# First feed-forward block of a two-layer AdaLN program: another order for VectorE's splits and key copies, five transfers of repeated weights instead of three, and the last row tiles of x1 turned behind a projection tile

## The edit

SyncE sends the repeated weights in five parts: two, two and four steps' worth for the first half, then four and four for the second, these last two each ahead of a pair of a key store and a key load. VectorE's order at the start becomes: two weighings, then a split and two key copies, twice, then the third weighing; the first half's residual goes ahead of the key copy of step 7. TensorE turns row tiles 0 and 1 after step 14's weight blocks, 2 and 3 after step 15, and 4 to 7 after the first projection tile; the first weight block of that chunk goes behind the second projection tile.

```diff
@@ -200,7 +200,7 @@
         he_ok = sem("he_ok")
         lah_ok, lal_ok, rw_ok, ah_ok, al_ok = (sem(n) for n in ("lah_ok", "lal_ok", "rw_ok", "ah_ok", "al_ok"))
         rwl_ok, lgf_done, lgf_cp, zh_ok, zl_ok = (sem(n) for n in ("rwl_ok", "lgf_done", "lgf_cp", "zh_ok", "zl_ok"))
-        bth_ok, cw_out, cw_in = sem("bth_ok"), sem("cw_out"), [sem(f"cw_in{i}") for i in range(3)]
+        bth_ok, cw_out, cw_in = sem("bth_ok"), sem("cw_out"), [sem(f"cw_in{i}") for i in range(5)]
         eh_ok, el_ok, ex_done, bw_done, ql_ok = sem("eh_ok"), sem("el_ok"), sem("ex_done"), sem("bw_done"), sem("ql_ok")
         ha_done, ha_cp, ob_done, ob_cp, out_done = (sem(n) for n in ("ha_done", "ha_cp", "ob_done", "ob_cp", "out_done"))
 
@@ -272,7 +272,7 @@
             return range(NJ) if half else (2, 3, 0, 1)
 
         def turned_bank(t):
-            return bank((4, 5, 0, 1, 4, 5, 6, 7)[t])
+            return bank((0, 1, 4, 5, 4, 5, 6, 7)[t])
 
         def hidden_ring(m, low):
             return rounded(M_ZR + (m % 2) * 1024 + low * 512)
@@ -364,15 +364,18 @@
                                  dap(cwT, (2 * first + e) * TOK + half * 512, [[0, R0], [2 * TOK, n], [1, 512]])).then_inc(cw_in[k], 16)
 
             repeat_weights(0, M_, M_U, 0, 2, 0)
-            repeat_weights(1, M_, M_U, 2, 6, 0)
+            repeat_weights(1, M_, M_U, 2, 2, 0)
+            repeat_weights(2, M_, M_U, 4, 4, 0)
             for half in range(2):
                 key_store(0, half)
                 key_load(1, half)
-            repeat_weights(2, A_, A_Z1, 0, 8, 1)
-            with sp.Fori(1, 3) as i:
-                for half in range(2):
-                    key_store(i, half)
-                    key_load(i + 1, half)
+            for half in range(2):
+                repeat_weights(3 + half, A_, A_Z1, half * 4, 4, 1)
+                key_store(1, half)
+                key_load(2, half)
+            for half in range(2):
+                key_store(2, half)
+                key_load(3, half)
 
             def queries(b, par, first=False):
                 if not first:
@@ -838,6 +841,11 @@
                 last.then_inc(tp_done, 1)
 
 
+            def turn_rows(t):
+                for j in range(NJ):
+                    last = tp(turned_bank(t)[:, j * P:(j + 1) * P], v(x1T, j * TOK + t * P, [1, P]))
+                last.then_inc(r_done, 1)
+
             for m in range(E0):
                 if m == E0 // 2:
                     for j in (2, 3):
@@ -854,25 +862,24 @@
                 if m == 14:
                     weight_job(0, 2, 272, 1, 1)
                     weight_job(0, 3, 272, 2, 2)
-
-            def turn_rows(t):
-                for j in range(NJ):
-                    last = tp(turned_bank(t)[:, j * P:(j + 1) * P], v(x1T, j * TOK + t * P, [1, P]))
-                last.then_inc(r_done, 1)
+                    pe.wait_ge(tp_act, 24)
+                    pe.wait_ge(tp_dve, 24)
+                    turn_rows(0)
+                    turn_rows(1)
 
             pe.wait_ge(wj_act, 4)
             pe.wait_ge(wj_dve, 4)
-            pe.wait_ge(tp_act, 24)
-            pe.wait_ge(tp_dve, 24)
-            for t in range(4):
-                turn_rows(t)
-            pe.wait_ge(x1_ok, 8)
-            for t in range(4, NT):
-                if t < 6:
-                    pe.wait_ge(r_cp, t - 3)
-                turn_rows(t)
-
-            pe.wait_ge(r_cp, 4)
+            turn_rows(2)
+            turn_rows(3)
+
+            def late_rows():
+                pe.wait_ge(x1_ok, 8)
+                for t in range(4, NT):
+                    if t < 6:
+                        pe.wait_ge(r_cp, t - 1)
+                    turn_rows(t)
+
+            pe.wait_ge(r_cp, 2)
             pe.wait_ge(xl_ok, 4)
 
             def turn(s, g, first):
@@ -908,10 +915,13 @@
                         last = mm(bank(t % 4), xl, wh, False, j == NJ - 1)
                     last.then_inc(pj_done, 1)
                     if known and c == 0 and t == 0:
+                        late_rows()
+                    if known and c == 0 and t == 1:
                         pe.wait_ge(r_cp, NT)
+                        weight_job(next_slot(c)[1], 0, next_slot(c)[2], base, base)
                     if not known or 0 <= s - 3 < NROT:
                         turn(s - 3, (t + 1) % 2, known and s < 5)
-                    if t < 4 and not (known and c == NCH - 1):
+                    if t < 4 and not (known and (c == NCH - 1 or (c == 0 and t == 0))):
                         after_wo = not known or 1 <= c <= 8
                         if t == 0 and after_wo:
                             weight_job(next_slot(c)[1], t, next_slot(c)[2], act=base)
@@ -1712,7 +1722,7 @@
             dve.wait_ge(rh_cp, 2)
             def weigh_hidden(m):
 
-                k = 0 if m < 2 else 1 if m < 8 else 2
+                k = 0 if m < 2 else 1 if m < 4 else 2 if m < 8 else m // 4 + 1
                 dve.wait_ge(cw_in[k], 32)
                 if m >= 4:
                     dve.wait_ge(eh_ok, m - 3)
@@ -1767,18 +1777,20 @@
                 tt(to(2), rp(4), wh, ALU.mult)
                 link(tt(to(3), rp(2), wl, ALU.mult))
 
-            for m in range(3):
+            for m in range(2):
                 weigh_hidden(m)
-            split_expert(0)
-            split_expert(1)
-            for q in range(4):
-                stage_keys(q)
+            for m in range(2):
+                split_expert(m)
+                stage_keys(2 * m)
+                stage_keys(2 * m + 1)
+            weigh_hidden(2)
             for m in range(E0 // 2):
                 weigh_hidden(m + 3)
                 split_expert(m + 2)
+                if m == 7:
+                    add_residual(0)
                 if m >= 2:
                     stage_keys(m + 2)
-            add_residual(0)
             tables(0, wq)
             tables(1, wk)
 
```

## The computation

```python
x = x + _L0_ffn_ref(_L0_cond_ref(x, ...), base_w, base_b, A, B, router_w)
x = x + _L1_ffn_ref(_L1_cond_ref(x, Wq, Wk, Wv, Wo, ..., k_cache, v_cache, ...), gate_w, lora_A, lora_B)

def _L0_ffn_ref(x, base_w, base_b, A, B, router_w):
    base_out = jnp.einsum('bsi,oi->bso', x, base_w) + base_b
    res_hidden = jnp.einsum('bsi,ri->bsr', x, A)
    logits = jnp.einsum('bsi,ei->bse', x, router_w)
    topw, topi = jax.lax.top_k(jax.nn.softmax(logits, axis=-1), 2)
    topw = topw / (jnp.sum(topw, axis=-1, keepdims=True) + 1e-06)
    combine = jnp.sum(jax.nn.one_hot(topi, 16) * topw[..., None], axis=-2)
    delta = jnp.einsum('bse,bsr,eor->bso', combine, res_hidden, B)
    return base_out + delta * 0.5

def _L1_cond_ref(x, Wq, Wk, Wv, Wo, q_norm_w, k_norm_w, k_cache, v_cache, block_table, cache_seqlens):
    q, k, v = x @ Wq.T, x @ Wk.T, x @ Wv.T        # heads of 128, root-mean-square norm and rotation of q and k
    kc = k_cache[block_table]                     # cached keys, gathered by page
    ...
```

## Baseline

| | |
|---|---|
| median of three executions | 1400.9 us (1399.77 to 1402.15) |
| the profiled execution: its own time / its span | 1399.45 us / 1397.6 us |
| TensorE matmuls busy | 1349.7 us, 97% of the span |
| VectorE / ScalarE / GpSimd busy | 67% / 68% / 43% |
| DMA moved | 299.35 MB, mean 214 GB/s |
| chain that ended last | PE 60%, issue 27%, POOL 7%, DVE 3% |

### Its profile

The page is one execution under the profiler, slowest core; times in us unless marked ns, Lnnn a source line. Parts: engine busy times, 40 slices in busy tenths (PEclk is TensorE's granted clock), DMA queues, the critical chain, the costliest instruction groups (busy, mean ns, idle before and its releaser), DMA issues.

```text
span 1397.6 us, 31186 instructions
## 1 busy us (share of the span) xinstructions
PE 1349.7 (97%) x8789; PEld 1210.6 (87%) x8789; DVE 940.2 (67%) x2781; ACT 952.4 (68%) x2768; POOL 599.5 (43%) x680
## 2 busy tenths in 40 slices
PE   4998799999999999999999999999999999999999
PEld 3875678888888887999999999999999998888876
DVE  6425456777667843888888888888888885333344
ACT  3112229999999964888998989899899885232331
POOL 3100002333333367867777777777777730000000
PEclk8899999999999999999999999999999999999999
DMA  6715864556564458888888888888898884354201
GB/s 189 275 40 146 248 210 164 184 161 212 170 192 139 155 180 289 293 292 281 272 293 294 308 291 284 286 286 287 304 301 294 278 277 140 90 172 131 102 1 61
DMA packets 233321, 299.35 MB, mean 214 GB/s; under 512 B 29130, under 2 KB 167946, under 8 KB 233266
## 3 DMA queue, kind: packets, MB, share of 16 engines
q1 hardware_dynamic: 202066, 193.93, 42.6%
q0 software_dynamic: 31200, 104.73, 22.6%
HBM read 236.59 MB, written 62.01 MB: 214 GB/s over the span
## 4 chain that ended last, share of the span: by engine, by line
PE 60%; issue 27%; POOL 7%; DVE 3%; DMA 1%; ACT 1%; POOLq 0%; SPq 0%; ACTq 0%; DVEq 0%
PE PS L656 51%; PE PS L653 9%; POOL x1T L586 4%; POOL A_ L608 2%; DVE R_ L1532 1%; DVE A_ L1529 1%; DMA M_<-in_L_cond_v_cache,idc 1%; DVE A_ L1532 1%; ACT R_ L1161 0%; DVE A_ L1535 0%; DMA A_<-in_L_cond_log_dt 0%; POOL M_ L630 0%; DVE M_ L1535 0%; POOL A_ L619 0%; DVE M_ L1532 0%
## 5 line engine op out<-in xcount | busy, mean ns | idle before, releaser
L656 PE MATMUL PS<-R_ 128*128 128x512 f32 (+2 forms) x3112 | 770.4, 391 | 2.2 <-DVE R_ L1532 1.8
L656 PEld LDWEIGHTS PS<-R_ 128*128 128x128 f32 (+1 forms) x3112 | 557.0, 188 | 94.8 <-issue 5.2
L1161 ACT ACTIVATE M_<-PS 128x512 f32<-128x512 f32 (+1 forms) x487 | 269.3, 554 | 136.6 <-PE PS L653 68.9
L1532 DVE TENSOR_TENSOR R_<-A_,R_ 128x416 fp32r<-128x416 f32 (+1 forms) x344 | 229.5, 669 | 170.4 <-ACT R_ L1161 168.2
L1161 ACT ACTIVATE R_<-A_ 128x416 fp32r<-128x416 f32 (+1 forms) x344 | 202.4, 598 | 163.1 <-PE PS L656 151.6
L653 PE MATMUL PS<-cst,M_ 128*128 128x128 f32 x1632 | 258.3, 280 | 20.8 <-DMA M_<-in_L_cond_k_cache 6.0
L608 POOL DMA_INDIRECT A_<-scratch_kT,idc x212 | 221.2, 1043 | 59.8 <-issue 55.5
L586 POOL TENSOR_TENSOR x1T<-x1T 128x512 f32<-128x512 f32 x80 | 103.1, 1289 | 309.9 <-DVE x1T L1532 309.8
L653 PEld LDWEIGHTS PS<-cst,M_ 128*128 128x128 f32 x1632 | 197.5, 145 | 32.0 <-issue 10.5
L656 PE MATMUL PS<-M_ 128*128 128x128 f32 (+1 forms) x1344 | 197.1, 290 | 3.9 <-DVE x1T L1529 1.9
L656 PE MATMUL PS<-M_,A_ 128*128 128x128 f32 (+3 forms) x1536 | 198.8, 275 | 0.0
(11 more groups left out here) (107 smaller groups left out, 1066.0 us busy)
## 6 DMA issues: line engine op xcount, KB each, us to landing
A_<-scratch_kT SPq DMA_DIRECT2D x300, 128.0 KB
scratch_qT<-M_ SPq DMA_DIRECT2D x32, 512.0 KB, 3.0
M_<-scratch_qT SPq DMA_DIRECT2D x32, 512.0 KB
scratch_oT<-M_ SPq DMA_DIRECT2D x30, 512.0 KB
A_<-scratch_oT SPq DMA_DIRECT2D x8, 1920.0 KB, 10.5
A_<-scratch_kpad POOLq DMA_DIRECT2D x4, 2048.0 KB, 12.1
M_<-in_L_cond_k_cache SPq DMA_DIRECT2D x8, 1024.0 KB, 9.7
scratch_kT<-A_ SPq DMA_DIRECT2D x8, 1024.0 KB, 5.2
```

Source lines behind the costliest of these rows:

```text
L656: return nc.tensor.matmul(o, l, r, start=start, stop=stop)
L1161: return nc.scalar.activation(o, i, ACT.Copy)
L1532: return ve.tensor_tensor(o, a, b, op)
```

## Forecast, written ahead of the run

TensorE was taken as the bound from 120 to 220 us; 4.1 + 1.3 + 3.8 + 2.8 + 0.6 = 12.6 us, less 2 us for transfers, gave 10.5 us gained: 1390.4 us, range 1386 to 1396.5 us.

## Measured

Run time went down by 1.1%.

The changed kernel takes 1386.5 us (median of four executions, 1384.31 to 1388.94) against 1401.4 us; the ratio is 0.9894, 95% interval 0.9878 to 0.9911. Run once more on another occasion it took 1389.8 us against 1401.0 us, ratio 0.9912, interval 0.9888 to 0.9935. So it is 0.9 to 1.1% faster, 11 to 15 us.

The account below looks back on a forecast made before the run.

Parts of the forecast that it names:

- the two main steps: TensorE's standstills at the start and at the fifth key load: 4.1 + 1.3 us and 3.8 us expected, plus clock gains.
- The start: Key-tile copies ahead of VectorE's third weighing: TensorE's 4.1 us wait goes, and 1.3 us of slow transposes.
- The wait for the fifth key load: TensorE's 5.96 us wait shrinks to about 2 us, 3.8 us gained, as the load comes earlier in the queue.
- the megabyte: Splitting the second half's weights puts 1 MB less ahead of the fifth key load, about 3.7 us at 276 GB/s.
- The clock behind that load: After the shorter wait TensorE keeps its clock: 1.9 us gained on twelve products, 0.9 us on eight key transposes.
- VectorE adding the residual ahead of a key copy: Takes one 0.6 us copy off TensorE's 1.89 us wait.
- The turned rows: The same 32 transposes, 3.66 us, only move, with TensorE nearly full around them: counted as zero.
- A short wait should not lower the clock: Behind the shortened fifth-key-load wait TensorE was to keep its clock: 1.9 us on products, 0.9 us on key transposes.
- The way to the other side: Weights ahead of the sixth key load cost a 6 us wait, late rows delay ScalarE: 1404 us; slower, chance 0.04.

## Review

### Why the prediction was right

The prediction said 1390.4 us, in a range from 1386 to 1396.5 us; the changed kernel took 1386.5 us against 1401.4 us, and 1389.8 us against 1401.0 us when run again. Both lie in the range, the first at its edge. The direction and the two main steps held. Counted in the trace from TensorE's first key transposes to the second layer's fifth projection tile, where the change acts, the gain is 13.8 us and the forecast's 10.5 us were too few; what was short is named below. Some 2 us were lost again later in both profiled executions, at a lowered clock that the forecast did not have, so that from the first key transposes to the end 11.6 us are left in the first of them. That this is so near to 10.5 us is partly luck.

The main cause, with its number: TensorE lost its two long stalls in the first feed-forward block, 5.5 us at the start (10.62 to 5.12 us from the first key transpose to the first expert product) and 4.2 us of waiting plus 2.8 us of lowered clock at the fifth 1 MB load of cached keys. With VectorE's order changed alone the kernel gained 0.34%, with the first half's weights split alone 0.35% (either repairs the start), with the second half's weights split alone 0.44% (the load); with all of it, 0.88 to 1.06%.

- **The start: 4.1 us of wait and 1.3 us of slow transposes were forecast, 5.4 us; 5.5 us came.** Right in size. But the prediction gave it to VectorE's order, copies ahead of the weighing that waits for weights. That is one of two sufficient causes: with the old order and the first half's six-step transfer cut into two and four steps, VectorE waited 1.35 us instead of 7.39, and the start took the same 5.11 us. The change does both, and at the start one of them is to spare.
- **The wait for the fifth key load: 3.8 us less was forecast, with 2 us taken off "for transfers that arrive no earlier than the queue allows", 1.8 us in all; it fell from 5.96 to 1.79 us, 4.2 us.** Right in mechanism: 1 MB of weights moved from ahead of this load to behind it, on a queue that is busy throughout. The 2 us were real: with VectorE's order alone TensorE came sooner than the load could, and the wait grew by 1.7 us, to 7.68 us.
- **The term that was mis-sized is the megabyte, priced at 3.7 us by a rate of 276 GB/s.** Against the kernel with VectorE's order alone the whole change waited 5.9 us less (7.68 to 1.79 us); with the second half's split alone the wait fell by 5.6 us (5.96 to 0.39 us). 5.9 - 1.7 = 4.2 us. In the profile with VectorE's order alone, the 10 us in which the 2 MB of weights came next in the queue (140 to 150 us) moved 194 GB/s with the transfers busy throughout (1.03), where the 10 us ahead of them, mostly key stores and loads, moved 312 GB/s; at 194 GB/s 1 MB is 5.4 us, an estimate. That the slow stretch is the weights follows from their place in the queue and their size; no run changed their form. Of the 3.3 us by which 10.5 us fell short of 13.8, this wait is 2.4 us; the others are 0.7 us of the turned rows and 0.5 us of the first products, both below, less 0.4 us at a later load.
- **The clock behind that load: 2.8 us were forecast; eight transposes and twelve matmuls together went from 6.88 to 4.09 us, 2.8 us.** Right.
- **VectorE adding the residual ahead of a key copy: 0.6 us was forecast; TensorE's wait for it is 1.29 us in all four profiles with this and 1.89 us in all four without.** Right, in the traces only; it was not tried alone.
- **The turned rows were counted as zero; the traces show 0.7 to 0.8 us, and the times do not resolve it.** With the rows put back the kernel took 1389.2 us beside 1389.8 us for the whole change, executions of each spread over 7 us. A first comparison across two occasions had shown 4 us for them; in the profiled executions a longer head (3.9 us, unchanged code) and one lowered clock (1.4 us) stood behind it. The prediction also missed 0.5 us of low clock in the first 36 product matmuls (8.92 to 8.43 us).
- **"A short wait should not lower the clock" was wrong as a rule.** At the fifth load it held (1.79 us of wait, full clock). But behind the later wait for the load of Wq, 2.4 to 3.0 us in every kernel, twelve matmuls took 3.0 us in five profiled executions and 4.5 to 4.6 us in three; behind one of the 1.89 us waits for the residual sixteen took 8.83 us instead of 7.13 us; and behind waits of 1.86 and 1.98 us for cached values at 558 us the clock fell in both profiles of the whole change. The first two came in kernels of the experiments; the last cost the change about 2 us of its gain.
- **The way to the other side did not come**: the weights' last part ahead of the sixth key load made no wait that the changed kernel's trace shows, and ScalarE's late rows did not hold up the first tiles. The wait for the load of Wq, 2.43 us before, was 2.83 and 2.43 us.

### What to carry to other kernels

Before counting a wait as gone because the engine's order is mended, see what the other engine will then run into: with the order alone TensorE started its products 5.5 us sooner and waited 1.7 us longer for the fifth load. Price a transfer that is to be moved by the rate at which the trace shows that very transfer, not its neighbours: 194 against 276 GB/s here. A bulk transfer that only a late step needs can be cut and its rest put behind the load that an earlier step waits for; here that alone paid 6 to 7 us (0.44% by ratio) with no byte less moved. And where 1% is at stake, count stages from a common mark in the trace, and set two kernels against each other on the same chip in the same run, not by medians of different occasions.

### What the runs showed of the hardware

The executions differ in code that no kernel changed, and the granted clock goes with it. From 40 to 60 us it was 0.91 in both profiles of the whole change, whose first key transposes began at 120.1 and 120.3 us, 0.80 before (121.7 us), and 0.60 and 0.61 in two of the experiments (124.5 and 124.2 us). The 25 executions of the kernel before on one chip ran from 1396.2 to 1404.6 us.

A wait of the same length can be followed by either level of the clock. Windows of the changed kernel and of the one with the rows put back (first run), just behind the end of the wait for the Wq load, in code that is the same in both:

```profile
188.00:192.00 4.00, 4.00 (x26) 3.42 (x25) 1.29 (x2) 1.09 (x2) 0.00 (x0) 1.00 1.10 311
```

```profile
192.00:196.00 4.00, 4.00 (x16) 3.28 (x15) 1.37 (x2) 1.19 (x2) 0.00 (x0) 0.57 1.09 290
```

The waits were 2.83 and 2.88 us; the clock stayed at 2.4 GHz in one and fell toward 1.2 GHz in the other, which then got 16 matmuls done in 4 us instead of 26. The Trainium skill, in "TensorE: Matmul & The Clock Gate", Part 1, says that the low level is the default, that activity releases it, and that the number of slow matmuls at a kernel's start differs from run to run of one kernel. These rows, from the middle of two kernels, show such a difference too.

A load issued earlier on a full queue does not arrive earlier by as much: with VectorE's order alone it was issued 6.8 us sooner, its issue took 10.03 us instead of 8.27, and TensorE had the data 5.2 us sooner (156.56 against 161.72 us). The Trainium skill, "DMA: Bandwidth & Descriptors", in "Queues, rings and completion order", says that on each DMA engine the descriptors of a queue are consumed in the order of the ring. The traces agree so far as putting 1 MB behind the load instead of ahead of it brought its transposes 6.9 us nearer to the first key transposes (40.01 to 33.15 us), of which 0.9 us came from the start.

Busy transfers are not equally fast: on the same queue, busy throughout, with VectorE's order alone, the stretch of mostly key stores and loads moved 312 GB/s (130 to 140 us, share 1.02), and the one in which the weights repeated over 64 partitions came next 194 GB/s (140 to 150 us, share 1.03). That it is their form that makes them slow is not shown.
